# An attention and expert block on one core: unread matmuls ahead of the first scores, and two kinds of step in later slots

## The diff under test

In the first batch the unread matmuls move ahead of the slot's scores and maxima, grow to six a slot in slots 35 to 38, and slot 39 gets twelve ahead of its first scores: 54 in place of 30. In the first period (b is 1) the load of x tile t+3 is issued one slot after the low half of tile t, two slots later than before; the order to wqkv's load and the stores of split weights changes with it. In the periods the statistics of the residual x1 (on VectorE, then GpSimd) and, a slot behind, its store come seven slots after the heads' turn, where they came six after.

```diff
 FIRST_BESIDE = beside_plan(...,
-                           heads=(106, 112, 118, 124, 148, 152, 156, 160), hlags=(2, 3, 5, 6),
+                           heads=(106, 112, 118, 124, 148, 152, 156, 160), hlags=(2, 3, 5, 7),
 BESIDE = beside_plan(...,
-                     heads=(109, 115, 121, 127, 148, 152, 156, 160), hlags=(2, 3, 5, 6),
+                     heads=(109, 115, 121, 127, 148, 152, 156, 160), hlags=(2, 3, 5, 7),
...
             if b is not None:
-                if b and k in s.turn:
-                    if b >= 2:
-                        turn_x(b, s.turn[k])
+                if b >= 2 and k in s.turn:
+                    turn_x(b, s.turn[k])
                     if s.turn[k] + 3 < TT:
                         load_x(b, s.turn[k] + 3)
+                if b == 1 and s.low.get(k - 1, TT) + 3 < TT:
+                    load_x(b, s.low[k - 1] + 3)
                 if b and k == (8 if b == 1 else 2):
                     load_wqkv(b)
...
                 turn_maxima(b, s.mturn[k])
+            if b == 0 and 29 <= k <= min(s.scores):
+                keep_busy(PAIR[1], wqkv[:, 0, 0, 0:P], xt0[0][:, 0, :], 3 if k < 35 else 6 if k < min(s.scores) else 12)
             if k in s.scores:
                 scores(b, s.scores[k])
             for i in s.maxima.get(k, ()):
                 maxima(b, i)
-            if b == 0 and 29 <= k < min(s.scores):
-                keep_busy(PAIR[1], wqkv[:, 0, 0, 0:P], xt0[0][:, 0, :], 3)
```

## What the kernel has to compute

```python
h = layernorm(x)
qk = (h @ Wqk.T + Wqk_b).reshape(b, n, 8, 16, 2)        # 8 heads of 16
q, k = qk[..., 0], qk[..., 1]                           # each turned to (b, head, n, 16)
v = (h @ Wv.T + Wv_b)                                   # the same
attn = softmax(q @ k.T, axis=-1) / sqrt(128)
x = x + layernorm((attn @ v) @ Wo.T + Wo_b)             # the residual of attention
h = layernorm(x)
ratio = mean(abs(h[:, 307:])) / (mean(abs(h[:, :307])) + 1e-8)
gates = softmax(concat([h, ratio]) @ gate_w + gate_b)
top_val, top_idx = top_k(gates, 2)                      # normalised; the choice is the first token's
out = sum(top_val[i] * expert(top_idx[:, 0, i], h))     # w1, tanh / gelu / silu, w2
x = x + layernorm(out)
```

## Where the time went without the edit

| what | us |
|---|---|
| median of three runs | 2001.57 |
| the profiled execution, its own time | 2010.99 |
| its span on the core | 2009.3 |
| TensorE busy in the span | 1915.8 (95%) |
| VectorE, ScalarE, GpSimd busy | 968.4, 712.2, 530.4 |
| share of TensorE's matmuls in the chain that ended last | 78% |
| from 252 us on: TensorE idle for VectorE's evacuation of zt (line 1630) | 8.4, six times |
| from 252 us on: TensorE idle for VectorE's low half of the heads (line 1490) | 7.7, six times |

### Its profile

How to read it: one execution, slowest core, us unless ns; L and a number is a source line. 1 busy time by engine, 2 the same in 40 slices (tenths; PEclk the granted TensorE clock), 3 DMA queues, 4 the chain that set the end, 5 groups by cost and what they waited for, 6 DMA issues and landing times.

```text
span 2009.3 us, 26325 instructions
## 1 busy us (share of the span) xinstructions
PE 1915.8 (95%) x10472; PEld 805.7 (40%) x10472; DVE 968.4 (48%) x1474; ACT 712.2 (35%) x868; POOL 530.4 (26%) x606
## 2 busy tenths in 40 slices
PE   6798789999999899999999989999999999999998
PEld 4312445433334445433334444533333444444443
DVE  6765744565434754376533754376533661121122
ACT  4157622234454332314454423213455432311211
POOL 7668578200022631000011632000002341000023
PEclk8879899999999999999999999999999999999999
DMA  6765487512313885502122686612212573212323
GB/s 235 245 238 193 152 312 250 181 54 75 115 53 116 228 264 127 179 38 89 64 106 96 185 248 175 173 69 74 95 74 100 156 219 145 84 53 93 127 87 123
DMA packets 179750, 285.81 MB, mean 142 GB/s; under 512 B 95776, under 2 KB 133920, under 8 KB 171040
## 3 DMA queue, kind: packets, MB, share of 16 engines
q1 hardware_dynamic: 179616, 284.04, 43.3%
HBM read 181.10 MB, written 81.92 MB: 131 GB/s over the span
## 4 chain that ended last, share of the span: by engine, by line
PE 78%; DVE 6%; POOL 6%; DMA 4%; SPq 3%; issue 2%; ACT 1%; POOLq 0%; DVEq 0%; ACTq 0%
PE ps L1114 30%; PE ps L1125 27%; PE ps L987 6%; PE ps L885 4%; PE ps L973 4%; PE ps L935 3%; POOL xres L788 2%; PE ps L901 2%; PE ps L1029 1%; SPq L555 1%; DMA scr_w<-wso 1%; SPq L526 1%; DMA out<-zt 1%; DVE mpart L1460 1%; DMA xt<-xrow 1%
## 5 line engine op out<-in xcount | busy, mean ns | idle before, releaser
L1125 PE MATMUL ps<-wring,hid 128*128 128x512 f16 x3072 | 697.7, 381 | 8.4 <-DVE zt L1630 8.4
L1114 PE MATMUL ps<-ht,wring 128*128 128x512 f16 x3072 | 690.2, 380 | 2.4 <-DMA wring<-scr_w 2.4
L1125 PEld LDWEIGHTS ps<-wring,hid 128*128 128x128 f16 x3072 | 289.8, 98 | 404.1 <-issue 70.1
L1114 PEld LDWEIGHTS ps<-ht,wring 128*128 128x128 f16 x3072 | 294.1, 98 | 378.9 <-issue 46.6
L1238 ACT ACTIVATE p<-ps 128x1024 f32<-128x1024 f32 x256 | 259.0, 1024 | 343.1 <-PE ps L973 342.4
L1456 DVE TENSOR_REDUCE mpart<-ps 128x2 f32<-128x1024 f32 x218 | 262.6, 1224 | 184.9 <-PE ps L935 184.4
L1611 DVE TENSOR_TENSOR hid<-act,hid 128x512 f16<-128x512 f32 x128 | 92.6, 723 | 326.8 <-ACT hid L1300 326.7
L1299 ACT ACTIVATE act<-ps,b 128x512 f32<-128x512 f32 x128 | 87.7, 685 | 340.2 <-PE ps L1114 340.1
L776 POOL TENSOR_TENSOR vare_y<-mv_y,eps 128x1 f32<-128x1 f32 x32 | 7.4, 232 | 691.6 <-DVE mv_y L1401 691.6
L1630 DVE SCALAR_TENSOR_TENSOR zt<-ps,tvs,zt 128x512 f32<-128x512 f32 x128 | 95.1, 743 | 165.6 <-PE ps L1125 165.2
L987 PE MATMUL ps<-p,v 128*32 128x512 f32 x1024 | 144.8, 639 | 0.5 <-ACT p L1238 0.4
(11 more groups left out here) (153 smaller groups left out, 1558.7 us busy)
## 6 DMA issues: line engine op xcount, KB each, us to landing
wring<-scr_w SPq DMA_DIRECT2D x63, 1024.0 KB, 5.7
scr_w<-wso SPq DMA_DIRECT2D x36, 512.0 KB, 7.6
xa<-in_x SPq DMA_DIRECT2D x32, 512.0 KB, 5.5
xres<-in_x SPq DMA_DIRECT2D x32, 512.0 KB, 4.5
scr_x<-xres SPq DMA_DIRECT2D x32, 512.0 KB, 3.0
scr_z<-zt SPq DMA_DIRECT2D x32, 512.0 KB, 2.6
zt<-scr_z SPq DMA_DIRECT2D x32, 512.0 KB, 4.8
x1b<-scr_x SPq DMA_DIRECT2D x32, 512.0 KB, 4.7
```

The lines of the kernel that those rows point to most:

```text
L1114: last = pe.matmul(dst, wring[:, slot, c, w, f % 2 * P:(f % 2 + 1) * P], ht[a][:, c, half * BANK:(half + 1) * BANK], start=third == 0 and ...
L1125: last = pe.matmul(dst, hid[a][:, c, t * P:(t + 1) * P], wring[:, 2 * dh:2 * dh + 2, c, w, :], start=c == 0 and i == 0, stop=c == DC - 1 a ...
```

## Timing with the edit

Run time went down by 0.88%.

| | before | after |
|---|---|---|
| median, us | 2002.18 (8 runs, 1997.93 to 2007.75) | 1983.30 (8 runs, 1976.45 to 1992.20) |
| ratio of after to before | | 0.9912, 95% interval 0.9894 to 0.9930 |
| the profiled execution, own time | 2010.99 | 1976.45 |
| its span | 2009.3 | 1974.7 |

The medians differ by 18.9 us, the two spans by 34.6 us: the execution profiled before was slower than any of the eight timed, and the one profiled after is the fastest of its eight. Differences between these two traces must therefore not be taken for the effect of the change. The ratio and its interval are worked out over all the runs; the ratio need not equal the quotient of the medians (here 0.9906).

What follows compares the result with a forecast made beforehand. Where the change acts first, TensorE was taken to set the pace, only because its clock is low. The terms 6 + 3 + 2 = 11 us off 2001.57 gave about 1990.5 us, range 1980 to 1999.

Steps and rivals of the forecast that it cites:

- 6 us from the unread matmuls: First batch: filling TensorE's 4.73 us wait for the first maxima holds the clock, 85 matmuls take 7 us less; 6 us counted.
- 3 us from the x loads: First period: a later x load lets an older store and split load leave earlier, against TensorE's 5.40 us idle; 3 us.
- 2 us from the residual statistics: Later statistics spare VectorE a wait for GpSimd's residual; 2 us counted of the 16 us TensorE idles for VectorE.
- bunch VectorE's work: Later statistics put VectorE's work in one slot; in the slow case this costs two or three evacuation waits of 2 us.
- The second stretch of low clock: TensorE from 131.50 to 152.80 us: low clock follows short gaps, which nothing in the change removes.
- The strongest way to not faster: Clock falls in the new stretch anyway and bunched statistics cost two or three evacuation waits of 2 us; then about 2004.

## Review

### Why the prediction was right, and where its sum was not

The time of 1983.30 us lies in the forecast range of 1980 to 1999 us and on the side forecast, faster by more than 0.2%. The sum behind it, 6 us from the unread matmuls, 3 us from the x loads and 2 us from the residual statistics, gives 11 of the 18.9 us, and with the wrong weights: the width of the range held the outcome, more than the sum did.

**The main cause of the measured 18.9 us is the residual statistics one slot later.** Put into the kernel before alone, they took it from 2001.92 to 1989.10 us, 12.8 us by the medians (ratio 0.9949, 0.9923 to 0.9975, which is 10.2 us, 5.0 to 15.4). What they shorten is VectorE standing in its program until GpSimd's residual is there: 37.5 us in 21 waits before, 17.1 us in 12 with the part alone. Those waits delayed VectorE's evacuations, and TensorE idled 16.1 us for zt (the experts' outputs) and the heads' low half; with the part alone 7.0 us. That the wait is what counts is shown by its opposite: with the statistics left in place and the residual one slot earlier, the kernel took 1991.67 us against 2002.22, and VectorE waited 20.6 us. The prediction named this mechanism and counted 2 of the 16 us: **this is the term that was mis-sized: 2 us counted, 12.8 measured by the medians**, and at least 5.0 by the interval. It feared that the statistics, now in one slot with the evacuation of y, would bunch VectorE's work. They do stand behind one another in the changed kernel, statistics of y and of the residual in one run without a gap, and TensorE waits less all the same: 2.6 us for zt and nothing for the heads' low half.

The change also moves the store of that residual one slot later, and VectorE then waits for the store (13.3 us in four waits). With the later statistics but the store left in its old slot, and neither of the other two parts, the kernel took 1981.70 us against 2002.22 (ratio 0.9902, 0.9867 to 0.9937), as little as with the whole change. So the store's move did not make the gain; whether it costs some of it is not shown, since the intervals with and without it overlap.

**The unread matmuls were counted at 6 us and gave 3.7 us alone** (1998.19 against 2001.92 us, ratio 0.9985, 0.9969 to 1.0001, so not clear of zero). The mechanism was right: the 4.73 us wait of TensorE for the first maxima (the row of maxima that the first scores need) is filled, and the clock behind it was 0.93 and 1.00 in the two traces with the filled wait (the unread matmuls alone, and the whole change) and 0.52 to 0.83 in the six without. Holding the unread matmuls at three a slot in the changed kernel brought the wait back (4.43 us) and the clock down to 0.82. The Trainium skill, in "TensorE: Matmul & The Clock Gate", section "HAM oscillation — how this bites in real kernels", describes a TensorE that falls to its low clock during waits for DMA; the traces agree in that (before, 0.81 over the wait and 0.52 behind it). The size is what came out smaller, though the 6 us lie at the edge of the interval (0.2 us slower to 6.2 us faster). It was taken from rows of one execution, at 0.52, which ran 2010.99 us where the median is 2002. Other executions whose first batch is that of before had 0.60 to 0.83 in the same stretch and their first expert at 240.7 to 245.2 us, not 252.5, as early as the 241.4 us with the wait filled: there was less to win than those rows promised.

**The second stretch of low clock was said to stay and is gone in every other trace.** From 131.50 to 152.80 us the profile before ran at 0.52; the traces of the changed kernel and of the six experiments all show 1.00 there, four of them with the first batch as it was before. It belonged to that execution. The Trainium skill, in "TensorE: Matmul & The Clock Gate", section "A second HAM failure mode: psum-queue depth-cycling", tells of short idle times between groups of matmuls that make the clock swing. Here the traces do not bear that out as a cause: gaps of 0.2 to 0.7 us preceded the fall in the profile before, but gaps of 0.2 to 1.4 us between 120 and 131 us left the clock at 1.00 in the trace of the changed kernel.

**The x loads were counted at 3 us and gave 5.0 us alone** (1996.90 against 2001.92 us, ratio 0.9970, 0.9956 to 0.9985, so the 3 us lie at the interval's edge). The wait of the first load no longer holds back an older store and a split load; with this part alone they left at 242.23 and 246.40 us, ahead of the x load at 257.52, where before they stood behind it at 267.97. TensorE's idle time ahead of its turn of x tile 3, which this was to shorten, fell from 5.40 to 1.41 us (2.80 us with the whole change), and the turn behind it ran at the high clock in 1.09 us where it had taken 1.97; that second gain was not counted, and it is not steady (1.24 us with the whole change, 1.97 us in the changed kernel with three unread matmuls a slot).

The three parts alone multiply to 0.9985 x 0.9970 x 0.9949 = 0.9904, and the whole measured 0.9912 (0.9894 to 0.9930): within the noise they add up. The intervals are too wide to show that none takes from another, and the later statistics with the store kept reached the whole's time without the other two parts.

**The strongest way to not faster did not come.** It was that the clock falls behind the filled wait all the same and the bunched statistics cost evacuation waits. In the trace of the changed kernel the clock stayed at 1.00, and the waits for zt went from 8.4 to 2.6 us.

### What to carry to other kernels

A wait of an engine that is half busy is dear when the instructions behind it in its program feed the engine that is full: look up what such an engine waits for, and move the waiting step back, or what it waits for forward, until the wait is gone, before counting the work that then stands in one place. On a queue that issues in order the same holds for a transfer with a wait: put it behind those that could already go. A clock fall read in one trace is one throw; before it is priced, compare the profiled execution's time with the median, and look at the stretch in a second execution.

### What the runs showed of the hardware

TensorE's granted clock behind a wait at the same place differs between executions of the same first batch. Behind 4.30 to 5.64 us of idle time at the first scores, the 23.30 us from 89.10 on ran at 0.52, 0.60, 0.61, 0.83 and 0.83 in the five traces that keep the first batch of before, that is at 1.2 GHz for a part of them and at 2.4 GHz for the rest. The stretches with the wait and, for the second, the one behind it, in the kernel before and in that with the later x loads alone (columns: length, busy us and number of instructions of TensorE, its weight loads, VectorE, ScalarE and GpSimd, then the granted clock, DMA share and GB/s):

```profile
84.40:89.10 4.70, 0.03 (x2) 0.04 (x4) 1.00 (x1) 0.00 (x0) 4.53 (x4) 0.81 0.23 77
```

```profile
84.40:89.10 4.70, 0.40 (x4) 0.01 (x2) 1.45 (x2) 0.00 (x0) 4.53 (x4) 0.74 0.22 75
89.10:112.40 23.30, 20.02 (x109) 4.36 (x111) 18.27 (x30) 14.08 (x15) 19.22 (x14) 0.83 0.63 210
```

The wait is much the same in both (4.73 and 4.30 us), and the next 23.30 us hold 85 matmuls at 0.52 in the first and 109 at 0.83 in the second. The length of the wait does not order them (5.64 us went with 0.60, 5.11 us with 0.83, 4.73 us with 0.52). What decides it was not tried.
